# Eight-core attention and gated-FFN kernel: transposes moved from TensorE to DMA, and a second PSUM pair

### What does this kernel compute?

```python
# X: (2, 8192, 1024) f32; wq, wk, wv: 1024x1024; FFN weights int32, hidden width 3072, scaled by 1/127
xn = layernorm(X)
q, k, v = xn @ wq, xn @ wk, xn @ wv
s = causal_softmax(q @ k.T / 32) @ v
h = silu(xn @ wg.T / 127) * (xn @ wu.T / 127)
g = silu(h @ wd.T / 127)
out = X + s * g
```

### What does the change do?

The key tiles, the softmax weights and the weighted sums are transposed by DMA from SBUF to SBUF (`dma_start_transpose`), all issued from SP's queue: 64 key tiles, 72 tiles of weights, and 14 of the 16 weighted sums. The last two weighted sums are still transposed by PE, into banks 0 to 3. ACT's copies `evict_kx` and `evict_p` and PE's `tr_k` and `tr_p` are gone. The row loads `load_k` move from SP's queue to GpSimd's. `pT` has three buffers instead of two. `mm_av` and `mm_proj` alternate between the PSUM pairs 4-5 and 6-7.

```diff
+L0 = FIRST[NSB - 1]
+PAIR, FREED = {}, {}
+_order = []
+for _n in range(N + 4):
+    if _n - 4 - L0 >= 0:
+        _order.append(("pj", _n - 4 - L0))
+    if 2 <= _n < N + 2:
+        _order.append(("av", _n - 2))
+for _x, _use in enumerate(_order):
+    PAIR[_use] = 4 + 2 * (_x % 2)
+    FREED[_use] = _order[_x - 2] if _x >= 2 else None
...
-    pT = at("pT", [128, 2, 8, 128], BF16, X + 4096)
+    pT = [at("pT0", [128, 8, 128], BF16, X + 4096),
+          at("pT1", [128, 8, 128], BF16, X + 6144),
+          at("pT2", [128, 8, 128], BF16, Z + 1280)]
...
+            def turn_k(u):
+                i, t = u // 8, u % 8
+                s.wait_ge(a_kn, u + 1)
+                if i >= 2:
+                    s.wait_ge(t_qk, FIRST[i - 1])
+                if u >= 4:
+                    s.wait_ge(d_kt[u % 4], 16 * (u // 4))
+                s.dma_start_transpose(
+                    out=kT[i % 2][:, :, t * 128:(t + 1) * 128],
+                    in_=vn[i % 3][:, t, :]).then_inc(d_kt[u % 4], 16)
...
+            def turn_o(f):
+                s.wait_ge(v_acc, L0 + f + 1)
+                if f >= 2:
+                    s.wait_ge(t_pj, f - 1)
+                s.dma_start_transpose(out=onT[:, f % 2, :, :],
+                                      in_=onb[:, f % 2, :]).then_inc(d_ot[f % 2], 16)
...
+            def turn_p(n):
+                nk = SLOTS[n][2]
+                s.wait_ge(a_exp, n + 1)
+                if n >= 3:
+                    s.wait_ge(t_av, n - 2)
+                s.dma_start_transpose(
+                    out=pT[n % 3][:, 0:4 * nk, :],
+                    in_=pb[:, n % 2, 0:nk * 512]).then_inc(d_pt[n % 3], 16)
+
+            for u in range(16):
+                turn_k(u)
+            for n in range(N + 5):
+                f = n - L0 - 3
+                if n < N:
+                    for u in XT_AT[n]:
+                        turn_k(u)
+                if 0 <= f < NT - 2:
+                    turn_o(f)
+                if n < N:
+                    turn_p(n)
+                if f == 0:
+                    s.wait_ge(d_gs[2], 80)
+                    load_tail(0)
+                    load_tail(1)
+                if f >= 2:
+                    store_out(f - 2)
+                    if f < NT:
+                        load_tail(f)
...
+            g.wait_ge(d_gs[1], 80)
+
+            def load_k(u):
+                row = (NSB - 1 - u // 8) * 1024 + (u % 8) * 128
+                g.dma_start(out=stage(u), in_=xk_h[row:row + 128, :]).then_inc(
+                    d_xs[stage_slot(u)], 16)
+
+            for u in range(NU):
+                if 8 <= u < 16:
+                    g.wait_ge(a_kn, u - 7)
+                elif u == 18:
+                    g.wait_ge(t_mq, 48)
+                elif u >= 20:
+                    g.wait_ge(a_kn, u - 3)
+                load_k(u)
...
-                src = bank(4, 2)
+                src = bank(PAIR["av", n], 2)
...
-                    v.wait_ge(t_ot, f - 1)
+                    v.wait_ge(d_ot[f % 2], 16 * (f // 2))
...
-            def evict_kx(u):
-                i, t = u // 8, u % 8
-                b = 6 + u % 2 if u < 16 else 7
-                a.wait_ge(t_kx, u + 1)
-                a.activation(out=kT[i % 2][:, :, t * 128:(t + 1) * 128],
-                             in_=bank16(b).rearrange("p (c q) -> p c q", q=128),
-                             func=AF.Copy).then_inc(a_kx, 1)
...
-                    a.wait_ge(t_pt, n - 1)
+                    a.wait_ge(d_pt[(n - 2) % 3], 16 * ((n - 2) // 3 + 1))
...
-            def evict_p(n):
-                nk = SLOTS[n][2]
-                a.wait_ge(t_pt, n + 1)
-                if n >= 2:
-                    a.wait_ge(t_av, n - 1)
-                a.activation(out=pT[:, n % 2, 0:4 * nk, :],
-                             in_=bank16(6, 512 * nk).rearrange("p (t q) -> p t q", q=128),
-                             func=AF.Copy).then_inc(a_pt, 1)
-
-            for n in range(N + 4):
-                xts = XT_AT[n] if n < N else []
-                for u in xts[:1]:
-                    evict_kx(u)
-                if 1 <= n <= N:
-                    evict_p(n - 1)
-                if n < N:
-                    softmax(n)
-                for u in xts[1:]:
-                    evict_kx(u)
-                if n < N:
-                    for u in LN_AT[n]:
-                        norm_k(u)
-                f = n - 3 - L0
-                if 0 <= f < NT:
-                    a.wait_ge(t_ot, f + 1)
-                    if f >= 2:
-                        a.wait_ge(t_pj, f - 1)
-                    a.activation(out=onT[:, f % 2, :, :],
-                                 in_=bank16(7).rearrange("p (c q) -> p c q", q=128),
-                                 func=AF.Copy).then_inc(a_ot, 1)
+            for n in range(N):
+                softmax(n)
+                for u in LN_AT[n]:
+                    norm_k(u)
+            for f in range(NT - 2, NT):
+                a.wait_ge(t_ot, f - NT + 3)
+                a.wait_ge(t_pj, f - 1)
+                a.activation(out=onT[:, f % 2, :, :],
+                             in_=bank16(2 * (f % 2)).rearrange("p (c q) -> p c q", q=128),
+                             func=AF.Copy).then_inc(a_ot, 1)
...
-            def tr_k(u):
-                i = u // 8
-                b = 6 + u % 2 if u < 16 else 7
-                t.wait_ge(a_kn, u + 1)
-                if u >= 16:
-                    t.wait_ge(a_kx, u)
-                elif u >= 2:
-                    t.wait_ge(a_kx, u - 1)
-                for c in range(DC):
-                    ins = t.transpose(bank16(b)[:, c * 128:(c + 1) * 128],
-                                      vn[i % 3][:, u % 8, c * 128:(c + 1) * 128], ident[:])
-                ins.then_inc(t_kx, 1)
...
             def mm_qk(n, h):
                 i, k, nk, _ = SLOTS[n]
-                t.wait_ge(a_kx, 8 * i + 4 * (h + 1))
+                if n == FIRST[i] + (i == 0 and h == 1):
+                    for d in d_kt:
+                        t.wait_ge(d, 16 * (2 * i + h + 1))
                 if h == 0 and n >= 2:
                     t.wait_ge(a_exp, n - 1)
                 for c in range(DC):
...
                 if h == nk - 1:
                     ins.then_inc(t_qk, 1)
 
-            def tr_p(n):
-                nk = SLOTS[n][2]
-                t.wait_ge(a_exp, n + 1)
-                if n >= 1:
-                    t.wait_ge(a_pt, n)
-                for x in range(4 * nk):
-                    ins = t.transpose(bank16(6)[:, x * 128:(x + 1) * 128],
-                                      pb[:, n % 2, x * 128:(x + 1) * 128], ident[:])
-                ins.then_inc(t_pt, 1)
+            def pair_free(use):
+                old = FREED[use]
+                if old is not None:
+                    t.wait_ge(v_f1 if old[0] == "pj" else v_acc, old[1] + 1)
+                return PAIR[use]
 
             def mm_av(n):
                 i, k, nk, _ = SLOTS[n]
-                t.wait_ge(a_pt, n + 1)
-                if n >= 1:
-                    t.wait_ge(v_acc, n)
-                if n - 2 - L0 >= 0:
-                    t.wait_ge(v_f1, n - 1 - L0)
+                b = pair_free(("av", n))
+                t.wait_ge(d_pt[n % 3], 16 * (n // 3 + 1))
                 for x in range(4 * nk):
                     for e in range(2):
-                        ins = t.matmul(bank(4 + e), pT[:, n % 2, x, :],
+                        ins = t.matmul(bank(b + e), pT[n % 3][:, x, :],
                                        vn[i % 3][:, x, e * 512:(e + 1) * 512],
                                        start=(x == 0), stop=(x == 4 * nk - 1))
                 ins.then_inc(t_av, 1)
 
             def tr_o(f):
                 t.wait_ge(v_acc, L0 + f + 1)
-                if f >= 1:
-                    t.wait_ge(a_ot, f)
+                t.wait_ge(a_exp, N)
                 for c in range(DC):
-                    ins = t.transpose(bank16(7)[:, c * 128:(c + 1) * 128],
+                    ins = t.transpose(bank16(2 * (f % 2))[:, c * 128:(c + 1) * 128],
                                       onb[:, f % 2, c * 128:(c + 1) * 128], ident[:])
                 ins.then_inc(t_ot, 1)
 
             def mm_proj(f):
-                t.wait_ge(a_ot, f + 1)
-                t.wait_ge(v_acc, min(N, L0 + f + 2))
-                t.wait_ge(d_wv, 16)
+                b = pair_free(("pj", f))
+                if f < NT - 2:
+                    t.wait_ge(d_ot[f % 2], 16 * (f // 2 + 1))
+                else:
+                    t.wait_ge(a_ot, f - NT + 3)
+                if f == 0:
+                    t.wait_ge(d_wv, 16)
                 for c in range(DC):
                     for e in range(2):
-                        ins = t.matmul(bank(4 + e), onT[:, f % 2, c, :],
+                        ins = t.matmul(bank(b + e), onT[:, f % 2, c, :],
                                        wv[:, c, e * 512:(e + 1) * 512],
                                        start=(c == 0), stop=(c == DC - 1))
```

(56 more changed lines are left out.)

### What does the profiler show before the change?

The page is one execution under the profiler, slowest core; times in us unless marked ns, Lnnn a source line. Parts: engine busy times, 40 slices in busy tenths (PEclk is TensorE's granted clock), DMA queues, the critical chain, the costliest instruction groups (busy, mean ns, idle before and its releaser), DMA issues.

```text
span 1262.7 us, 17650 instructions; the slowest of 8 cores (1259.6 to 1262.7 us)
## 1 busy us (share of the span) xinstructions
PE 1187.1 (94%) x6309; PEld 577.1 (46%) x6432; DVE 451.9 (36%) x769; ACT 497.7 (39%) x807; POOL 16.7 (1%) x35
## 2 busy tenths in 40 slices
PE   1899999999999999999978999999999999999985
PEld 0444444444444444444434555555555554444442
DVE  3641122111110000412045565555545544354444
ACT  2531111111110000047878776665656553332221
POOL 1000000000000000000000000000000000000000
PEclk9999999999999999999999999999999999999999
DMA  9529552211004041412033221221111003232333
GB/s 191 181 32 152 84 84 47 37 34 34 1 1 84 25 92 40 144 56 96 33 97 106 82 84 68 68 59 43 51 51 51 17 1 67 92 113 97 125 126 116
DMA packets 25572, 93.57 MB, mean 74 GB/s; under 512 B 2960, under 2 KB 3088, under 8 KB 24592
## 3 DMA queue, kind: packets, MB, share of 16 engines
q1 hardware_dynamic: 21024, 67.28, 16.2%
q0 software_dynamic: 4464, 25.17, 12.0%
HBM read 105.02 MB, written 12.58 MB: 93 GB/s over the span
## 4 chain that ended last, share of the span: by engine, by line
PE 90%; DVE 3%; DMA 2%; issue 2%; ACT 2%; SPq 0%; DVEq 0%; ACTq 0%
PE ps L568 25%; PE ps L657 18%; PE ps L632 17%; PE ps L584 13%; PE ps L677 5%; PE ps L618 4%; DMA xst<-xq 2%; PE ps L613 2%; PE ps L644 2%; PE ps L598 2%; DVE bn L270 0%; PE ps L667 0%; DVE smax L327 0%; DVE bn L271 0%; DVE outt L375 0%
## 5 line engine op out<-in xcount | busy, mean ns | idle before, releaser
L568 PE MATMUL ps<-xnq,wgu_b 128*128 128x512 bf16 x1504 | 332.9, 381 | 3.3 <-ACT xnq L402 1.3
L632 PE MATMUL ps<-kT,qT 128*128 128x512 bf16 x1066 | 252.6, 379 | 3.0 <-ACT kT L474 1.9
L657 PE MATMUL ps<-vn,pT 128*128 128x512 bf16 x1046 | 242.8, 381 | 6.3 <-DVE outt L375 3.4
L568 PEld LDWEIGHTS ps<-xnq,wgu_b 128*128 128x128 bf16 x1536 | 151.0, 98 | 184.2 <-issue 5.8
L584 PE MATMUL ps<-wd_b,hact 128*128 128x512 bf16 x753 | 165.1, 379 | 1.9 <-DVE hact L309 1.1
L632 PEld LDWEIGHTS ps<-kT,qT 128*128 128x128 bf16 x1088 | 104.9, 98 | 121.3 <-issue 3.1
L429 ACT ACTIVATE silu_t<-ps 128x512 bf16<-128x512 f32 x96 | 57.4, 598 | 260.4 <-PE ps L568 260.3
L309 DVE TENSOR_TENSOR hact<-silu_t,ps 128x512 bf16<-128x512 bf16 x96 | 66.1, 689 | 256.5 <-PE ps L568 256.5
L657 PEld LDWEIGHTS ps<-vn,pT 128*128 128x128 bf16 x1088 | 103.7, 98 | 116.7 <-issue 6.0
L518 ACT ACTIVATE pT<-ps 128x1024 bf16<-128x1024 bf16 (+1 forms) x72 | 70.2, 976 | 174.0 <-PE ps L644 174.0
L327 DVE TENSOR_REDUCE smax<-ps 128x1 f32<-128x1024 f32 (+1 forms) x72 | 83.9, 1165 | 100.0 <-PE ps L632 98.4
(11 more groups left out here) (60 smaller groups left out, 699.3 us busy)
## 6 DMA issues: line engine op xcount, KB each, us to landing
wgu_b<-wgu POOLq DMA_DIRECT2D x24, 512.0 KB, 6.8
stgR<-xk SPq DMA_DIRECT2D x24, 512.0 KB, 4.0
stgX<-xk SPq DMA_DIRECT2D x24, 512.0 KB, 3.5
xst<-xq SPq DMA_DIRECT2D x16, 512.0 KB, 15.3
stgA<-xk SPq DMA_DIRECT2D x16, 512.0 KB, 4.7
xres<-xq SPq DMA_DIRECT2D x16, 512.0 KB, 4.4
out<-outt SPq DMA_DIRECT2D x16, 512.0 KB, 2.9
wd_b<-wd POOLq DMA_DIRECT2D x4, 1536.0 KB, 16.4
```

Of the source, the lines that this page charges most:

```text
L568: ins = t.matmul(bank(b + w), wgu[:, hb % 6, w, cc, :], xnq[:, cc, c * 512:(c + 1) * 512], start=(cc == 0), stop=(cc == DC - 1))
L632: ins = t.matmul(bank(2 * (n % 2) + h), qT[:, c, k * 128:(k + 1) * 128], kT[i % 2][:, c, h * 512:(h + 1) * 512], start=(c == 0), stop=(c = ...
L657: ins = t.matmul(bank(4 + e), pT[:, n % 2, x, :], vn[i % 3][:, x, e * 512:(e + 1) * 512], start=(x == 0), stop=(x == 4 * nk - 1))
```

### How fast was the old version?

| | before |
|---|---|
| Median of 3 runs (lowest to highest) | 1265.22 us (1264.77 to 1265.58) |
| The profiled execution: its own time / its span on the slowest core | 1264.2 us / 1262.7 us |
| Spans of the 8 cores | 1259.6 to 1262.7 us |
| Busy PE / DVE / ACT / POOL | 94% / 36% / 39% / 1% |
| Share of PE in the chain that ended last | 90% |
| Mean busy share of the 16 DMA engines, 860 to 1200 us | 0.21 |
| Granted PE clock of that core, 860 to 1200 us | 1.00 |

### Did it help?

Run time went down by 4.6%.

The kernel after takes 1207.4 us (median of 4 runs, 1204.4 to 1209.9) against 1265.2 us before: a ratio of 0.954, with a 95% interval of 0.952 to 0.956, or 58 us less.

What follows compares the result with a forecast made beforehand. The prediction took PE to bound the attention: 104 us less PE work and waits gives 1161 us, plus 7 us in the second block and 14 us at block boundaries makes 1182 us, range 1155 to 1300 us.

Steps and rivals of the forecast that it cites:

- That PE bounds the attention, and that the DMAs keep up in most of it: In the attention, PE's matmuls follow almost without a gap; 1161 us would result if the DMAs always keep up.
- The size of PE's saving, forecast as 90 us: PE's transposes were busy 42.1 + 39.2 + 9.8 us; all but two of sixteen sums (1.2 us) go.
- 8 us of waits for ScalarE: Some 8 us in which key transposes waited for ACT's copies were to go with PE's transposes.
- 21 us of losses to DMA transposes: Losses added to 1161 us: 7 us in the second block and 14 us at seven block boundaries.
- The second PSUM pair, priced by 6 us of waits near the end: Near the end, the second pair was to remove four waits for DVE, 6 us.
- The price of a DMA transpose, estimated as 3 us of the queue: Each of 150 DMA transposes, one after another on one queue, was to take about 3 us of its time.
- The strongest way to the other side: Transposes slower than plain copies: at 6 us each about 1391 us, break-even near 4.8 us; chance of slower 0.30.
- The loss in the second block, forecast as 7 us: The second block's 4 slots, 29 us, were to be too short for 12 transposes, 36 us: 7 us lost.
- 14 us for the latency of the last key tile at seven block ends: At each of 7 block boundaries, 2 us were added for the latency of the last key tile.

### Why was the prediction right in direction and too large in size?

The forecast was 1182 us, 83 us less than before, in a range of 1155 to 1300 us; the kernel took 1207.4 us, 58 us less.

**The main cause.** The kernel became 58 us faster because TensorE no longer makes 146 groups of eight 128x128 transposes, which cost it 0.45 us each, 66 us in all, on the path that sets the end. Given back the same 146 groups, of data that nobody reads, the kernel took 1266.2 us, as before (ratio 1.0007, 0.9987 to 1.0026). On the slowest cores, new waits for DMA transposes take 26.0 us away, and waits for ScalarE (13.5 to 3.6 us) and VectorE (9.2 us to none) that the change ends give back 19 us: 66 - 26 + 19 is 59 us, the difference of their spans, 1262.7 and 1203.6 us. Since short waits do not show as idle time, this sum is good to a few us only.

**That PE bounds the attention, and that the DMAs keep up in most of it: right.** From 700 to 1000 us PE was busy without a gap, a slot took 6.91 us, and the stretch of the five middle blocks (from the fifth weighted sum to the first product with wv) fell from 393.1 to 357.4 us.

**The size of PE's saving, forecast as 90 us: the step that was wrong.** It took the busy time of the groups, 42.1 + 39.2 + 9.8 us, as their cost. The busy time of a group overlaps the next one: eight transposes are listed as 0.61 us, but the next product starts 0.45 us after the first of them. 146 x 0.45 is 66 us, 24 us less than was forecast. That is nearly the whole difference between the forecast, 1182 us, and the measured 1207.4 us. That the other terms cancel is luck: 8 us of waits for ScalarE were forecast to go and 9.9 us went, 6 us for VectorE and 9.2 us went, 21 us of losses to DMA transposes and 26.0 us came.

**The second PSUM pair, priced by 6 us of waits near the end: as a part of the change it is worth far more, hidden in the 90 us.** Of the waits of before 9.2 us went, near the 6 us. But with one pair the kernel took 1229.9 us, so the pair is worth 22.5 us beside the DMA transposes. The old transposes gave VectorE time to empty the pair; once they are gone, PE waits for it (24.1 us before the weighted sums in the kernel with one pair). Both parts together were summed rightly as "PE's time goes"; without the second pair, which the freed PSUM banks made room for, only 35 us would have been gained.

**The price of a DMA transpose, estimated as 3 us of the queue: too high as a fixed price, and right in the second block for another reason.** One holds SP's queue for 1.22 us in the median, takes about 1.3 us of all 16 DMA engines, and lands in 2.8 us. In the second block, the one place where the forecast made the price count (12 transposes, 36 us), the queue did take 34.4 us for them on the slowest core, because the DMA engines were full there; with half of the bytes of the later row loads it took 24.9 us. The strongest way to the other side, a transpose slower than 4.8 us each, did not come about.

**The loss in the second block, forecast as 7 us: right place, too small.** PE waited 16.4 us in the first blocks on the slowest core (8.4 us of it for key tiles, 4.4 to 9.4 us by core). The cause was put down to the queue at a fixed price for each transpose; the queue was indeed a link of the chain, but it was held because row loads and transposes together fill the DMA engines (busy share 0.99 from 640 to 690 us, 0.40 before), and the last key tile landed 7.6 us after its issue. With half of the bytes of later row loads the waits fell to 6.1 us and the kernel took 1196.2 us, 11 us less. The kernel before had 7.6 us of waits for ScalarE's copies of keys in the same blocks, so they still come out 3 us shorter.

**14 us for the latency of the last key tile at seven block ends: wrong.** Only the end of the second block had a wait for key tiles; all later ones had none.

**Not forecast:** a wait of 3.2 us for transposed weights at 1028 us, after the 2 MB load of wv is issued at 1011.5 us, and 6.4 us of waits for transposed sums near the end, of 5.6 us from issue to landing. That the load causes the first was not tried by a run, but the times of all eight cores point to it: the tile of weights whose transpose was issued 2.4 us after the load landed 11.6 to 14.6 us after its issue, where 2.8 us is the median, and in each case 0.5 to 0.6 us after the load itself. The waits for DMA transposes differ by core, 13.4 us on the core with the shortest span and 26.0 us on that with the longest, and the spans now lie between 1188.2 and 1203.6 us instead of within about 3 us.

### What carries over to other kernels?

Price work that leaves a full TensorE by the distance from its start to the start of the next group, not by the busy column, in which neighbours overlap. The same overlap hides short waits from the idle column, so compare stages by their start times too. Before such work is removed, see which other engine used that time: here VectorE emptied the only PSUM pair in it, and a second pair was worth 22 us of the 58. DMA transposes of up to 256 KB ran once or twice per slot of 7 us here without a wait (34 of them from 860 to 1000 us), but they share the DMA engines with the loads, and the waits that are left lie where most of both meet.

### What did the runs show of the hardware that was not expected?

An SBUF-to-SBUF transpose of up to 256 KB held the issuing queue for 1.22 us in the median, and for up to 5.46 us where the DMA engines were full (the transpose of weights issued at 670.0 us, in a stretch with a busy share of 0.99). Its landing took 2.8 us in the median for a tile of weights and 13.9 us at most on the slowest core. It took about 1.3 us of all 16 engines, where a row load of the same bytes took 0.9 us. The Trainium skill, "DMA: Bandwidth & Descriptors", section "Issuing engines are not separate DMA queues", says that DMAs issued from different engines run on the same 16 DMA engines and interleave; the trace agrees, since halving loads that GpSimd issues shortened waits for transposes that SP issues, from 16.4 to 6.1 us. And after a wait of 8.45 us eight matmuls took 3.57 us instead of 1.89 us, at a granted clock of 0.50, the lower level (1.2 GHz), so the wait cost 1.7 us more than its length.
